# Dense queries and keys in the second attention, 128-row similarities in the first

### What does this kernel compute?

```
h  = mixer(x)                                    # (32, 256, 256)
h  = concat([cls_tok, h], axis=1)                # (32, 257, 256)
# first attention: 16 heads, q and k of 16, v of 64, each with unit length
sim  = einsum('bhid,bhjd->bhij', q, k)
out  = tanh_norm(einsum('bhij,bhjd->bhid', square(relu(sim)), v))
h    = h + out @ Wout
# second attention, in y = layernorm(h), n = rmsnorm(y, g1): 16 heads of 16
q = n @ Wq;  c = n @ Wdkv;  k = c @ Wuk;  v = c @ Wuv
a = softmax(where(causal, q @ k.T / 4, -1e9));   y = y + (a @ v) @ Wo
# experts: the best 2 of 8 per token, hidden 512, silu
h = h + y + moe(rmsnorm(y, g2))
```

### Which lines change?

In the first attention the queries of the two heads of a step go into two tiles (`qs[:, 0]` and `qs[:, 1]`) whose other 64 rows are zero, so one matmul of 128 rows and 512 columns gives both heads' similarities; the matrix that spreads the output scales has 80 rows for 48. In the second attention the query and key weights are no longer padded to 32 columns a head: two heads of different groups share 32 rows, and ScalarE's copies out of PSUM, with a scale of 0 or 1 per row, make the two masked forms. The last key's scores are read off the queries' scores, and its values are added in the division, which now takes two groups at once. The order of the parts changes on every engine.

```diff
@@ first attention, TensorE: sim @@
-                for t in range(LT):
-                    for hh in range(2):
-                        rows = slice(64 * hh, 64 * hh + 64)
-                        last = pe.matmul(ps[:, hh, t * L:(t + 1) * L], ks[rows, p, t * P:(t + 1) * P], qs[rows, p, :],
-                                         start=True, stop=True, skip_group_check=True)
+                for t in range(LT):
+                    last = pe.matmul(ps[:, t, :].rearrange("p (a n) -> p a n", a=2), ks[:, p, t * P:(t + 1) * P],
+                                     qs[:, :, p, :], start=True, stop=True, skip_group_check=True)
@@ spread_scale @@
-                    pe.matmul(ps[:, bank, p % 2 * L:(p % 2 + 1) * L], v.ind48[:, p * P:(p + 1) * P], scs[:], start=True,
+                    pe.matmul(ps[:, bank, p % 2 * L:(p % 2 + 1) * L], v.ind80[:, p * P:(p + 1) * P], scs[:], start=True,
@@ second attention, ScalarE @@
-            def copy_queries(j, d, half):
-                act.wait_ge(q_done, 2 * j + half + 1)
-                act.activation(qT[:, d, 2 * half:2 * half + 2, :],
-                               ps[:, BA + half, :].rearrange("p (g n) -> p g n", g=2), ACT.Copy).then_inc(q_copied, 1)
+            def copy_keys(j, d):
+                act.wait_ge(k_done, j + 1)
+                for b in range(2):
+                    act.activation(kT[:, d].rearrange("p (c b) n -> p b c n", b=2)[:, b, :, 1:1 + L],
+                                   ps[:, BA, :].rearrange("p (c n) -> p c n", c=2), ACT.Identity,
+                                   bias=v.onerow[:, b:b + 1], scale=v.half[:, b:b + 1]).then_inc(k_copied, 1)
+            def copy_queries(j, d, c):
+                act.wait_ge(q_done, 2 * j + c + 1)
+                for b in range(2):
+                    act.activation(qT[:, d, 2 * c + b, :], ps[:, (BA, BB)[c], 0:L], ACT.Copy,
+                                   scale=v.half[:, b:b + 1]).then_inc(q_copied, 1)
             def powers(i, g):
+                act.wait_ge(own_done, 4 * i + g + 1)
+                act.activation(ownp[:, g], own[:, g], ACT.Exp).then_inc(own_exp, 1)
                 for b in range(2):
                     act.wait_ge(t_done, 2 * (4 * i + g) + b + 1)
-                    if b:
-                        act.activation(pcT[:, g % 2, :], ps[0:4, 3, FREE:FREE + 1], ACT.Exp).then_inc(exp_done, 1)
@@ ScalarE, sample @@
                 powers(i, 1)
                 if behind:
-                    copy_keys(j, e, 0)
+                    copy_keys(j, e)
                 copy_output(i, 1)
+                powers(i, 2)
+                copy_output(i, 2)
+                if before:
+                    token_squares(i, x)
                 if behind:
                     copy_values(j, e)
-                if before:
-                    token_squares(i, x)
-                powers(i, 2)
+                powers(i, 3)
                 if behind:
                     copy_queries(j, e, 0)
-                copy_output(i, 2)
-                if behind:
-                    copy_keys(j, e, 1)
-                powers(i, 3)
@@ VectorE: maxima, divide @@
+                dve.tensor_tensor(own[:, g], ps[:, 0:4, L], nm[:, g % 2, 1, :, DK * (1 - g % 2)],
+                                  ALU.add).then_inc(own_done, 1)
-            def divide(i, g):
-                dve.wait_ge(back_done, 4 * i + g + 1)
-                dve.reciprocal(rec[:, g % 2], out[:, :, :, DK]).then_inc(rec_done, 1)
...
+            def divide(i, d, c):
+                dve.tensor_tensor(add[:, :, 1], vlast[:, d, 8 * c:8 * c + 8].rearrange("p (g h) d -> p g h d", g=2),
+                                  ownp[:, pair].unsqueeze(3).to_broadcast([P, 2, 4, DK + 1]),
+                                  ALU.mult).then_inc(add_done, 1)
+                dve.wait_ge(back_done, n + 1)
+                dve.tensor_tensor(ow[:], out, add[:].rearrange("p g t h r -> p (g t h) r"), ALU.add).then_inc(ow_done, 1)
+                dve.reciprocal(rec[:], ow[:, :, DK]).then_inc(rec_done, 1)
...
@@ VectorE, sample @@
-                maxima(i, 0, (lambda i: place(i, d)) if before >= 2 else None)
+                maxima(i, 0)
                 lower_queries(i, d, 0)
                 if before:
-                    divide(i - 1, 2)
-                    divide(i - 1, 3)
+                    divide(i - 1, e, 1)
+                    norm_tokens(i, e, v.xcls if before == 1 else x)
+                maxima(i, 1, (lambda i: place(i, d)) if before >= 2 else None)
+                lower_queries(i, d, 1)
+                if behind == 2:
+                    norm_stats(i + 2, d)
+                if behind:
+                    last_value(j, e)
+                if before >= 2:
+                    give_slots(i, d)
+                maxima(i, 2)
+                lower_queries(i, d, 2)
                 if behind:
                     class_keys(j, e)
+                divide(i, d, 0)
+                if before:
+                    result(i - 1, e)
+                if behind == 2:
+                    unit_rows(i + 2, d)
+                maxima(i, 3, read_logits if before else None)
+                lower_queries(i, d, 3)
                 if before:
                     choose(i)
...
@@ TensorE @@
             def scores(i, d, g):
                 n = 4 * i + g
-                if g % 2 == 0:
-                    pe.wait_ge(q_copied, 2 * i + g // 2 + 1)
-                    pe.wait_ge(k_copied, 2 * i + g // 2 + 1)
+                pe.wait_ge(q_copied, 4 * i + g + 1)
...
             def mask_keys(i, g, first=None):
+                pe.wait_ge(own_done, 4 * i + g + 1)
+                if first:
+                    first(i)
...
-                pe.matmul(ps[0:4, 3, FREE:FREE + 1], kb[:, d, g, :], qx[:, g % 2, L - 1:L], start=False, stop=True,
-                          skip_group_check=True)
...
-                pe.matmul(ps[:, OB + g % 2, L - 1:L], vc[:, d, g, :], pcT[:, g % 2, :], start=False, stop=True,
-                          skip_group_check=True).then_inc(pv_done, 1)
@@ TensorE, sample, as it is after @@
+                scores(i, d, 0); weigh(i - 1, 1 - d, 3); queries(i, 1); turn(j)
+                turn_maxima(i, 0); mask_keys(i, 0, counts); lowered_scores(i, d, 0)
+                latent(j); turn_back(i - 1, 1)
+                scores(i, d, 1); weigh(i, d, 0); turn_tokens(i, 1 - d, behind); turn_output(i - 1)
+                turn_maxima(i, 1); mask_keys(i, 1, logits 0); lowered_scores(i, d, 1)
+                last_values(j); keys(j)
+                scores(i, d, 2); weigh(i, d, 1, behind > 0); output(i - 1, 0)
+                turn_maxima(i, 2); mask_keys(i, 2, logits 1); lowered_scores(i, d, 2)
+                turn_back(i, 0); output(i - 1, 1)
+                scores(i, d, 3); weigh(i, d, 2); values(j)
+                turn_maxima(i, 3); mask_keys(i, 3); lowered_scores(i, d, 3)
+                queries(j, 0)
```

More of the change, by code:

```diff
@@ L283, in _ @@
             dve.tensor_scalar(ss[:], ss[:], L2_EPS ** 2, None, ALU.max).then_inc(cls_lift, 1)
[L284 to L289, removed]
+            dve.wait_ge(ld_w, 288)
+            for c in range(2):
+                for k in range(KT):
+                    dve.tensor_scalar(v.wqp[:, k, c * P:(c + 1) * P].rearrange("p (h b d) -> p b h d", h=4, b=2),
+                                      wq2[:, k, c * P:(c + 1) * P].rearrange("p (b h d) -> p b h d", b=2, h=4),
+                                      DK ** -0.5, None, ALU.mult)
+                dve.tensor_copy(v.wukp[:, c * P:(c + 1) * P].rearrange("p (h b d) -> p b h d", h=4, b=2),
+                                wuk[:, c * P:(c + 1) * P].rearrange("p (b h d) -> p b h d", b=2, h=4))
             dve.wait_ge(cls_rn, 1)
@@ L491, in keep_parts, with lay_out_keys, lay_out_queries @@
                                      part[64 * hh:64 * hh + 64].bitcast(F32)).then_inc(out, 16)
[L493 removed]
+            def lay_out_keys(c, moved):
                 for hh in range(2):
[L496 removed]
+                    for at in (0, 32):
                         to = 64 * hh + at
[L498 to L499 removed]
+                        sp.dma_start(ks[to:to + 32, 4 * c:4 * c + 4].bitcast(F32).rearrange("p m n -> p (m n)"),
+                                     v.kparts[c, hh].rearrange("a (r m) n -> (a r) (m n)", m=4)).then_inc(moved, 16)
+            def lay_out_queries(c, moved):
+                for hh in range(2):
+                    for at, n in ((0, 0), (32, 1)):
+                        to = 64 * hh + at
+                        sp.dma_start(qs[to:to + 32, hh, 4 * c:4 * c + 4].bitcast(F32).rearrange("p m n -> p (m n)"),
+                                     v.qparts[c, hh, n:n + 2].rearrange("a (r m) n -> (a r) (m n)",
+                                                                        m=4)).then_inc(moved, 16)
             def spread_heads(j, c):
@@ L2047, in latent, with keys @@
                 last.then_inc(lat_done, 1)
-            def keys(j, half):
+            def keys(j):
```

(88 more changed lines are left out.)

318 lines of the change are left out of this document (135 added, 183 removed).

### Where does the old version spend its time?

The page is one execution under the profiler, slowest core; times in us unless marked ns, Lnnn a source line. Parts: engine busy times, 40 slices in busy tenths (PEclk is TensorE's granted clock), DMA queues, the critical chain, the costliest instruction groups (busy, mean ns, idle before and its releaser), DMA issues. The chain is left out here.

```text
span 3332.5 us, 69096 instructions
## 1 busy us (share of the span) xinstructions
PE 3075.5 (92%) x22960; PEld 2320.1 (70%) x22961; DVE 2038.0 (61%) x5211; ACT 1413.8 (42%) x2884; POOL 1095.9 (33%) x965
## 2 busy tenths in 40 slices
PE   3999999999999999999859999999999980899998
PEld 1677777777777777777537777777777760799997
DVE  4667767776776777677425666666666654344444
ACT  0444454454445445444314444444444432344443
POOL 3333443343244334334211222222222221344444
PEclk7999999999999999999869999999999995899999
DMA  3342343244234324423100001001001005454444
GB/s 80 89 102 64 87 101 85 69 98 101 68 84 101 85 69 98 98 61 93 48 18 18 34 30 38 32 31 38 32 32 36 31 31 152 71 77 76 76 78 69
DMA packets 160728, 223.15 MB, mean 67 GB/s; under 512 B 30033, under 2 KB 125202, under 8 KB 160674
## 3 DMA queue, kind: packets, MB, share of 16 engines
q1 hardware_dynamic: 134738, 187.50, 22.3%
q0 software_dynamic: 25936, 34.95, 6.7%
HBM read 125.26 MB, written 97.08 MB: 67 GB/s over the span
## 5 line engine op out<-in xcount | busy, mean ns | idle before, releaser
L657 ACT ACTIVATE R<-psA 128x1024 f32<-128x1024 f32 x256 | 263.0, 1027 | 149.4 <-PE psA L1143 146.7
L849 DVE TENSOR_TENSOR PR<-R 128x1024 f32<-128x1024 f32 x256 | 321.8, 1257 | 0.0
L66 POOL TENSOR_TENSOR vrn<-vsm,inv_root 128x16 f32<-128x16 f32 x64 | 214.5, 3352 | 320.0 <-DVE vsm L828 320.0
L1869 DVE TENSOR_REDUCE m_nm<-psC 128x4 f32<-128x516 f32 (+1 forms) x256 | 239.5, 958 | 130.9 <-PE psC L2141 130.2
L2489 POOL DMA_INDIRECT out_rows<-e_y,e_dest x137 | 212.2, 1549 | 322.4 <-DMA out_rows<-e_y,e_dest 208.5
L1158 PE MATMUL psA<-PR,V 128*64 128x258 f32 x2048 | 285.8, 400 | 0.0
L662 ACT ACTIVATE oTs<-psA 128x258 f32<-128x258 f32 x256 | 98.8, 386 | 411.9 <-PE psA L1158 409.8
L1740 ACT ACTIVATE m_PT<-psC 128x770 f32<-128x770 f32 x256 | 197.7, 799 | 154.9 <-PE psC L2170 154.9
L1203 PE MATMUL psA<-wout,OT 128*128 128x256 f32 x1024 | 259.2, 397 | 0.4 <-DVE OT L891 0.4
L1657 POOL DMA_INDIRECT xg<-r_tn,r_idx x130 | 127.8, 983 | 358.6 <-DMA xg<-r_tn,r_idx 241.9
L1203 PEld LDWEIGHTS psA<-wout,OT 128*128 128x128 f32 x1024 | 188.8, 194 | 35.7 <-issue 1.1
(11 more groups left out here) (419 smaller groups left out, 7726.9 us busy)
## 6 DMA issues: line engine op xcount, KB each, us to landing
ks<-kparts SPq DMA_DIRECT2D x256, 128.0 KB, 3.3
qs<-qparts SPq DMA_DIRECT2D x256, 128.0 KB, 3.6
e_x<-xg SPq DMA_DIRECT2D x143, 129.0 KB
xraw<-in_x SPq DMA_DIRECT2D x66, 256.0 KB
qparts<-qh SPq DMA_DIRECT2D x128, 128.0 KB, 2.4
kparts<-kh SPq DMA_DIRECT2D x64, 128.0 KB, 2.5
kparts<-kl SPq DMA_DIRECT2D x64, 128.0 KB, 2.4
qparts<-ql SPq DMA_DIRECT2D x64, 128.0 KB, 2.4
```

The source lines that it names most:

```text
L66: return pool.tensor_tensor(out, x, e.to_broadcast(list(out.shape)), ALU.pow)
L657: act.activation(R[:, p % 2], ps[:, 0:2, :].rearrange("p a (t n) -> p a t n", t=LT), ACT.Relu).then_inc(relu_done, 1)
L849: dve.tensor_tensor(PR[:, p % 2, :, :, 0:L], R[:, p % 2], R[:, p % 2], ALU.mult).then_inc(prob_done, 1)
L1869: dve.tensor_reduce(nm[:, t, :, DK], ps[:, 0:4, cols], AX.X, ALU.max, negate=True).then_inc(max_done, 1)
```

### How fast was the old version?

| what | value |
|---|---|
| time, median of 3 runs (lowest, highest) | 3332.42 us (3327.59, 3339.62) |
| the profiled execution's own time, and its span | 3334.22 us, 3332.5 us |
| TensorE busy, 83 to 1500 us (first attention) | 1404.02 of 1417 us, granted clock 0.99 |
| VectorE and ScalarE busy there | 1004.03 and 676.01 us |
| TensorE busy, 1640 to 2750 us (mostly second attention) | 1028.30 of 1110 us, granted clock 0.97 |
| VectorE, ScalarE and GpSimd busy there | 645.37, 445.01 and 275.37 us |
| a group of the second attention, from 2223.80 us: masks and scores (TensorE, L2135, L2141) | 0.60 and 0.94 us |
| maxima of one group there, two reductions (VectorE, L1869; run together 1.83 us from 2201.38) | 0.70 and 1.22 us |
| transposes, lowering, scores again (L2150, L1874, L2170) | 0.44, 0.42 and 0.94 us |
| powers, two parts (ScalarE, L1740) | 0.81 and 0.79 us |
| start to start: last key's matmul (L2165, 2204.23) to the scores behind it | 0.12 us |
| start to start: last value's matmuls (L2188, 2202.04) to the keys' (L2057, 2202.35) | 0.31 us |
| start of one group's scores (L2141) to the next group's, from 2207.85 us | 7.09, 9.39, 7.45 and 7.48 us |

### What was predicted before the run?

TensorE, nearly always busy, was taken to set the pace until each head group's chain takes over. From 3332 us, 48 us (second attention) and 35 us (first attention) were subtracted: 3249 us, range 3190 to 3305.

### Faster or slower?

Faster: a run takes 3.0% less time than it did.

| what | value |
|---|---|
| time after, median of 4 runs (lowest, highest) | 3235.89 us (3221.8, 3240.61) |
| time before, beside it, median of 4 runs | 3333.36 us (3327.59, 3339.62) |
| ratio | 0.970, 95% interval 0.9665 to 0.9735 |
| the profiled execution after: time, span | 3235.83 us, 3234.2 us |

The time fell by 97.5 us; 83 had been forecast. The head of the page after, with busy time, share and instructions per engine: TensorE has 146 us less work than the 3075.5 us of before, VectorE 84 us more than the 2038.0 us of before.

The account below looks back on a forecast made before the run.

Parts of the forecast that it names:

- TensorE's work falls by 4.3 us per sample, 1.5 us of it comes back.: Second attention: query, key, last-key and last-value matmuls removed, 4.3 us of TensorE per sample; 1.5 us saved, 48 us in all.
- The sum of a sample: 29.9 us.: Second attention: chain of four head groups plus VectorE's delays, query copy, placing and logits; about 29.9 us per sample for 31.4.
- four times 6.8 us: Second attention: each group's chain of scores, maxima, transposes, lowering, scores again and powers takes about 6.8 us, 27 us per sample.
- placing and logits: Second attention: claimed to add some 0.6 us to a sample's chain.
- VectorE's part: Second attention: four-step division on VectorE should delay two maxima by 0.5 and 0.9 us; placing and logits add some 0.6 us.
- The copy of the first queries behind the last powers costs 0.5 us.: Second attention: next sample's first queries, copied only after the last powers, delay its first scores by 0.5 us.
- The first attention gives back 35 us.: First attention: 128-row similarities and the 80-row spread together expected to give about 1.1 us per sample back, 35 us.
- first ground: First attention: work ahead of 64-row or 48-row matmuls is slower; eight projection records take 1.93 us before 48-row, 1.64 before 80-row.
- second source: First attention, similarities: four 64-row matmuls take 0.43 us, two 128-row ones about 0.47 us, but work ahead of 64-row ones is slower.

### Why was the prediction right, and where its steps missed?

The main cause of the 97.5 us is in the second attention. Four parts of a sample's TensorE work went (half the query and key matmuls, those of the last key and the last value) and the rest was put where TensorE waits anyway, so that it no longer stands between one group's powers and the next group's scores; the loop over 32 samples became 50.5 us shorter, from 993.6 to 943.1 us. The second cause is one matrix in the first attention, 80 rows for 48: put back alone it costs 29.7 us (3265.6 us for 3235.9).

**"TensorE's work falls by 4.3 us per sample, 1.5 us of it comes back."** Right in mechanism, and in size for what comes back: 1.6 us per sample. The 4.3 us are distances from start to start; by TensorE's busy time in the loop the work fell by 3.3 us per sample. The trace shows both halves of the step. TensorE's busy time in the loop fell by 107 us and its idle time rose by 52 us, now spent on the maxima (37.7 us of waits) and on the copied queries (35.6 us). The work that was removed was not worth the same everywhere. In the kernel before, leaving out only the last value's matmuls (1.24 us per sample) changed nothing: TensorE was busy for 25 us less in the same 995 us. They stood in the 1.83 us of a group's maxima, for which TensorE waits anyway. In the changed kernel, computing queries and keys twice (2.6 us per sample) cost 2.1 us of them. What links the two is the order: before, the projection of the last value, the keys, the output projection and the logits stood in a row behind the second group's scores computed again, and the third group's scores came 5.43 us behind these; eight records of the queries stood so behind the third and fourth group's (3.40 and 3.50 us). After, the output goes in halves into the places that the removed matmuls left, the logits ahead of the key masks, and these three steps take 2.86, 2.86 and 3.72 us, the last because it waits for the copied queries. The new order is no gain without the smaller work: with queries and keys twice the loop took 1011.7 us, 18 us more than before.

**The sum of a sample: 29.9 us.** It came out at 29.7 us on the mean of the loop, but by terms that offset each other, which is luck. As written, four times 6.8 us, 0.5 and 0.9 us for two late maxima, 0.5 us for the copy and 0.6 us for placing and logits make 29.7 us, not 29.9. An unhindered step took 6.83 us, as forecast. VectorE's part was forecast at 2.0 us and took 1.5 us: two maxima start 0.56 and 0.80 us late (1.57 and 1.81 us behind their scores, for 1.01 us where nothing hinders them), near the 0.5 and 0.9 us, and these two steps became 0.7 us longer each, with placing and logits in them, so the 0.6 us for these two were about 0.5 us too many. A third, of the first group, was not forecast: 0.3 us late in the sample shown, though the step there (6.90 us) is hardly longer for it.

**"The copy of the first queries behind the last powers costs 0.5 us."** The mechanism is right, the size too small: from the fourth group's scores computed again to the next scores it takes 0.86 us more than in the other groups. TensorE's masks wait 1.00 us for the copy in the trace. With that wait moved behind the masks the step became 0.66 us shorter and the loop 11.4 us, 0.36 us per sample; it was not more because VectorE then started the first maxima later.

**"The first attention gives back 35 us."** The size is right: 35.7 us in its stage, and 1.11 us by the median period of a sample (48.52 to 47.41 us) for the 1.1 us forecast. Its first ground is right too: work ahead of a 48-row matmul is slower. Eight records of the output projection take 1.92 us ahead of a 48-row matmul and 1.54 us ahead of an 80-row one, and the four records of the first spread take 0.67 us with 48 rows and 0.47 us with 80. The Trainium skill's page "TensorEngine Tiling (Array Packing)", section "Key Properties", states that a change of tiling mode drains TensorE; the trace fits this, with 0.38 us ahead of each 48-row matmul behind full-array ones. The forecast counted the similarities as a second source, and that part missed: they brought nothing. With the 48-row matrix, a sample took 48.45 us with 64-row similarities and 48.59 us with 128-row ones. What stands ahead of 64-row similarities is slower, as forecast, in five of the eight steps (by 0.09 to 0.28 us), but the two 128-row matmuls themselves take 0.46 to 0.65 us to the next start where the four 64-row ones took 0.34 to 0.44 us, more than the 0.47 us forecast for them, and eat it up. The 80-row matrix alone is worth the whole 1.1 to 1.2 us.

**The stretch that was left out.** The forecast of the whole time subtracted two terms, one for each attention. Between the two loops the kernel became 9.2 us shorter (66.4 to 57.2 us). From the first transposes of the second attention to the first masks it took 18.9 us before (1719.93 to 1738.83) and 12.9 us after (1681.09 to 1693.94), because 4 query and 4 key records stand ahead of the first scores, where 16 and 8 stood. The granted clock there is 0.56 before and 0.63 after, between its two levels of 1.2 and 2.4 GHz, behind a stretch in which TensorE was mostly idle: eight query records took 3.78 us for the 1.89 of the loop. With the queries and keys computed twice, 8 and 8 records, the same stretch took 14.4 us, so 1.6 us of these 6 us are shown by a run; the rest is the second half of the queries, read from the trace alone. The other 3 us are, by the traces, shorter presets and fewer class-token matmuls. With this stretch the sum would have been 92 us of the 97.5.

### What carries over to other kernels?

Ask of every matmul that a change removes which wait it stands in: in one order 1.24 us per sample were worth nothing, in the other 2.6 us were worth 2.1. Work that fills a wait is worth removing only if something from the critical stretch can move into its place. A forecast of such a step needs both sides: what TensorE gives back, and what the engine that now sets the pace adds. And when a wait is moved, look at who takes the time next: of 0.66 us won ahead of the first scores, VectorE took 0.44 back. Count also what comes ahead of the first iteration, where the same matmuls run at a lower clock. And between full matmuls, try a contraction of 48 rows with zeros up to 80, as here: the zeros were free and the change of shape was not. For four 64-row matmuls put together into two of 128 rows the same did not hold.

### What did the runs show of the hardware?

What a matmul of 48 rows among 128-row ones costs more than one of 80 rows lies ahead of it and not in it: the eight records ahead take 1.92 us for 1.54. The two records themselves take 0.43 us with 48 rows and 0.42 us with 80.

Four 64-row matmuls of 256 columns start two at a time and still hold TensorE for 0.43 us; two 128-row matmuls with the same 1024 columns in all take 0.46 to 0.65 us to the next start. In the kernel before, two of a step's four start at 1040.7 us, the other two at 1040.9 us, and the next matmul at 1041.14 us. Why the second pair starts 0.2 us behind the first is not shown. The timeline, then the starts in the stretches 1040.69 to 1040.9 us and 1040.69 to 1041.1 us:

```profile
1040.71 0.50 PE L1143 MATMUL psA<-qs,ks 64*128 64x256 f32 x4
1041.14 0.48 PE L1203 MATMUL psA<-wout,OT 128*128 128x256 f32 x1
```

```profile
L1143 PE MATMUL psA<-qs,ks x2: 383/383/383, 1040.7 to 1040.7; 64*128 64x256 f32 x2
L1143 PE MATMUL psA<-qs,ks x4: 277/330/383, 1040.7 to 1040.9; 64*128 64x256 f32 x4
```

One comparison of the ranking on VectorE, `r_gt` of 128x128, took 0.28 us in the kernel before and 2.02 us in the sample shown here, 2.09 us in the one with the wait moved, with no wait shown. Both times GpSimd was adding `m_hyk` beside it and VectorE's next operation began within 0.1 us of the end of that addition. In the run with queries and keys computed twice the addition fell on the comparison ahead of it, `r_eqm`, which took 1.44 us, and again the next began within 0.1 us of the addition's end. VectorE and GpSimd in the timeline of the kernel after:

```profile
2108.21 0.28 DVE L1929 TENSOR_TENSOR r_eqm<-r_lg 128x128 f32<-128x128 f32 x1
...
2108.41 2.02 DVE L1930 TENSOR_TENSOR r_gt<-r_lg 128x128 f32<-128x128 f32 x1
2108.99 1.28 POOL L1640 TENSOR_TENSOR m_hyk<-m_h,m_y 128x512 f32<-128x512 f32 x1
...
2110.35 0.16 DVE L1931 TENSOR_REDUCE r_mx<-r_lg 128x2 f32<-128x16 f32 x1
```

The maxima of the next sample's first group, which come behind that ranking in VectorE's program, start 1.30 us behind their scores (2113.18 against 2111.88), 0.3 us late. That the addition holds up the comparison is not shown: no run moved or removed either.
